# An audio tower kernel: the order of two ScalarE copies in one iteration of four

**Profiler page.** How to read it: one execution, slowest core, us unless ns; L and a number is a source line. 1 busy time by engine, 2 the same in 40 slices (tenths; PEclk the granted TensorE clock), 3 DMA queues, 4 the chain that set the end, 5 groups by cost and what they waited for, 6 DMA issues and landing times.

```text
span 1562.7 us, 30922 instructions
## 1 busy us (share of the span) xinstructions
PE 1452.6 (93%) x9278; PEld 1408.4 (90%) x9278; DVE 1107.0 (71%) x3107; ACT 964.0 (62%) x2133; POOL 1151.6 (74%) x935
## 2 busy tenths in 40 slices
PE   5899999899993399999999999999999999999996
PEld 4798888788882399999999999999999999999996
DVE  2589889788887367676666666676767676666764
ACT  1578777677773256565666656565666666565653
POOL 2137877677777378888888888888888888888885
PEclk7899999999997599999999999999999999999998
DMA  1356866445432244445454545445444545445443
GB/s 41 116 143 125 148 131 128 89 78 93 86 83 64 82 84 92 106 95 104 93 106 96 101 98 102 104 92 107 93 104 95 104 98 100 106 92 106 95 104 49
DMA packets 171976, 153.64 MB, mean 98 GB/s; under 512 B 56499, under 2 KB 148530, under 8 KB 171811
## 3 DMA queue, kind: packets, MB, share of 16 engines
q0 software_dynamic: 60160, 63.58, 25.7%
q1 hardware_dynamic: 111650, 88.08, 21.8%
HBM read 56.90 MB, written 58.49 MB: 74 GB/s over the span
## 4 chain that ended last, share of the span: by engine, by line
PE 65%; DMA 0%; issue 0%; POOL 0%; SPq 0%; DVE 0%; ACT 0%; POOLq 0%
PE ps_hid L1431 31%; PE ps_y L1442 21%; PE ps_y L1444 9%; PE ps_xT L1416 4%; POOL out L1330 0%; DMA xrow<-normalized_tokens,tab 0%; DMA tab<-slot_table 0%; SPq L1299 0%; SPq L1296 0%; DVE xmain_lo L1374 0%; SPq L1304 0%; ACT xmain_hi L1339 0%; DVE xrest_lo L1375 0%; SPq L1294 0%; POOL xrow L1318 0%
## 5 line engine op out<-in xcount | busy, mean ns | idle before, releaser
L1330 POOL DMA_INDIRECT out<-yrow,tab x276 | 438.3, 1588 | 124.3 <-issue 101.1
L1442 PE MATMUL ps_y<-wout,hid_hi 128*128 128x384 f32 x1656 | 483.4, 362 | 0.0
L1318 POOL DMA_INDIRECT xrow<-normalized_tokens,tab x276 | 384.4, 1393 | 100.7 <-issue 71.7
L1395 DVE SCALAR_TENSOR_TENSOR hid_lo<-ps_hid,hid_hi 128x384 fp32r<-128x384 f32 x552 | 308.0, 558 | 197.1 <-ACT hid_hi L1360 197.1
L1444 PE MATMUL ps_y<-wout,hid_lo 128*128 128x192 f32 x1656 | 414.6, 250 | 0.0
L1360 ACT ACTIVATE hid_hi<-ps_hid 128x384 fp32r<-128x384 f32 x552 | 271.7, 492 | 221.2 <-PE ps_hid L1431 221.2
L1444 PEld LDWEIGHTS ps_y<-wout,hid_lo 128*128 128x128 f32 x1656 | 316.4, 191 | 0.0
L1442 PEld LDWEIGHTS ps_y<-wout,hid_hi 128*128 128x128 f32 x1656 | 311.1, 188 | 0.0
L1043 POOL DMA_INDIRECT slot_table<-entry,idx x224 | 226.6, 1012 | 67.2 <-issue 66.6
L1368 ACT ACTIVATE yrow<-ps_y,tab 128x192 f32<-128x192 f32 x276 | 116.5, 422 | 160.0 <-PE ps_y L1444 158.6
L1431 PE MATMUL ps_hid<-xmain_hi,wmain_hi 128*128 128x384 f32 x552 | 187.5, 340 | 2.1 <-DVE xrest_lo L1375 2.1
(11 more groups left out here) (286 smaller groups left out, 2716.6 us busy)
## 6 DMA issues: line engine op xcount, KB each, us to landing
wrest<-wi_rest_all SPq DMA_DIRECT2D x92, 384.0 KB, 3.0
out<-h SPq DMA_DIRECT2D x64, 192.0 KB, 4.4
normalized_tokens<-xn SPq DMA_DIRECT2D x64, 192.0 KB
p<-in_x SPq DMA_DIRECT2D x127, 64.0 KB
wo_all<-in_L_ffn_wo SPq DMA_DIRECT2D x8, 576.0 KB
xrow<-normalized_tokens,tab POOLq DMA_INDIRECT x276, 3.3
out<-yrow,tab POOLq DMA_INDIRECT x276
normalized_tokens<-xn SPq DMA_DIRECT2D x64, 64.0 KB
```

What stands on the lines that cost most here:

```text
L1318: pool.indirect_dma_start(xrow[:, b % 3, j, :], None, xs_dram, bass.IndirectOffsetOnAxis(ap=tab[:, b % 4, j, 0:1].bitcast(I32), axis=0), b ...
L1330: pool.indirect_dma_start(out, bass.IndirectOffsetOnAxis(ap=tab[:, b % 4, j, 0:1].bitcast(I32), axis=0), yrow[:, b % 2, j, :], None, bound ...
L1395: dve.scalar_tensor_tensor(hid[1][:, f, :], ps_h[:, f % 3, 0:TB], 0.0, hid[0][:, f, :].bitcast(F32), ALU.max, ALU.subtract).then_inc(h_lo, 1)
L1442: pe.matmul(ps_y[:, j, 0:2 * D], slots_f[0], wout[:, b % 2, f, :, :].rearrange("p h d -> p (h d)"), start=(f == 0), stop=False)
```

**Timings so far.**

- median of 3 runs: 1563.49 us (1562.54 to 1564.4)
- profiled execution, its own time: 1564.44 us
- its span in the profile: 1562.7 us
- busy: TensorE: 1452.6 us (93%)
- busy: VectorE: 1107.0 us (71%)
- busy: ScalarE: 964.0 us (62%)
- busy: GpSimd: 1151.6 us (74%)
- granted TensorE clock, mean: 0.969 of full speed

**Computes.**

```python
patches = _unfold_patches(x)                       # 255 patches of 128 samples, 64 apart
h = einsum('bpk,ek->bpe', einsum('bpd,kd->bpk', patches, W1), W2) + b2
h = h + attention(_layernorm(h), memory, Wq, bq, Wk, bk, Wv, bv, Wo, bo)
h = h + moe(_layernorm(h), w_router, wi, wo)

def _layernorm(x, eps=1e-05):
    m = jnp.mean(x, axis=-1, keepdims=True)
    v = jnp.var(x, axis=-1, keepdims=True)
    return (x - m) / jnp.sqrt(v + eps)
```

**Modification.** On ScalarE the scaling of the patches becomes a function that is called ahead of the copy of `v`, as before, or, in iterations in which `routed(t, 7)` gives a group, behind it. The other engines' programs stay as they were.

```diff
+        def scaled_patches(n):
+            act.wait_ge(r_ready, n + 1)
+            wait(act, pt_tr, n)
+            for k in range(2):
+                ins = act.activation(pt[:, k, :], p[:, n % 4, k, :], ACT.Copy, scale=r1[:, k:k + 1])
+            ins.then_inc(pt_ready, 1)
+
...
-            if t < B:
-                n = t
-                act.wait_ge(r_ready, n + 1)
-                wait(act, pt_tr, n)
-                for k in range(2):
-                    ins = act.activation(pt[:, k, :], p[:, n % 4, k, :], ACT.Copy, scale=r1[:, k:k + 1])
-                ins.then_inc(pt_ready, 1)
+            deviating = routed(t, 7) is not None
+
+            if t < B and not deviating:
+                scaled_patches(t)
             if 0 <= t - 1 < B:
                 n = t - 1
                 act.wait_ge(v_mm, n + 1)
                 wait(act, pv_mm, n - 1)
                 act.activation(v[:, n % 2, :, 0:DX], ps_s[:, :, 0:DX], ACT.Copy).then_inc(v_cp, 1)
+            if t < B and deviating:
+                scaled_patches(t)
```

**Outcome.** Change in run time: -0.27%.

| | before | after |
|---|---|---|
| median of 13 runs each, taken in turn | 1564.4 us | 1560.28 us |
| ratio, 95% interval | | 0.9973 (0.9965 to 0.998) |
| span in the profile | 1562.7 us | 1558.3 us |
| busy: ScalarE | 964.0 us | 963.2 us |
| busy: GpSimd | 1151.6 us | 1150.8 us |

The kernel became 4.1 us faster, 0.27%. No engine does less work; only waits went. The diff moves later lines by 6 or 7, so that L813 of before is L819 of after.

What follows compares the result with a forecast made beforehand. The prediction took TensorE as nearly always busy in the attention stage, up to about 480 us, except waiting for v. Gains of 0.4 to 0.8 us in 13 occurrences, likeliest 6 us in all, gave 1557.5 us, from 1553 to 1561.

Steps and rivals of the forecast that it cites:

- `v` moves into ScalarE's idle time and the scores start early: Attention stage, deviating iteration: the 0.48 us copy of v fills ScalarE's idle time; scores are computed while ScalarE awaits r1.
- about half of the wait moves to `pT`, which leaves 0.8 us: Deviating iteration: of TensorE's 1.55 us wait, some 0.8 us is gained; the remaining half moves from v to pT.
- GpSimd takes 0.35 us of it back in the next iteration: Iteration behind the deviating one: GpSimd has only 0.46 us idle ahead of r1, so about 0.35 us is given back.
- 5 to 10 us: Total gain in the attention stage: 0.4 to 0.8 us for each of 13 occurrences, likeliest 6 us.
- the first two deviating iterations: First two of 14 occurrences: no sending ahead of r1, so the forecast had them bring nothing.
- The way to the other side: GpSimd paces all four iterations, gain waited away at r1, two early iterations cost 0.5 us each: 1564.5 us; no separate chance.

**Why the prediction was right, and where a term was too large.**

**The main cause.** The kernel became 4.1 us faster because TensorE no longer waits for the copy of `v` in the deviating iteration, the one in four in which GpSimd computes `r2` ahead of `r1`. That wait was 1.55 us in the first six groups of four sequences that have sends ahead of `r1`, and 1.12 us in five later ones. These 11 regular groups each became 0.43 to 0.47 us shorter (27.16 to 26.72 us in one). They did not become 1.55 us shorter: in the first six TensorE still waits 0.44 to 0.47 us for `pT`, and in all 11 GpSimd, which has four sends and `r1` to do in each iteration, holds `r1` back in the next one. With one send left out of that next iteration in both orders, which leaves slots of the expert table empty, the new order was worth 10.2 us (1547.94 against 1558.16 us) and not 4.1, and 0.83 to 0.86 us in 11 of the groups with sends.

**That `v` moves into ScalarE's idle time and the scores start early: right.** The copy starts 0.54 us behind the one ahead of it, when its product ends, and the scores wait for nothing. The Trainium skill, in "Perfetto Trace Analysis", section "Tensor Engine Instruction (MATMUL, LD_WEIGHTS)", calls ScalarE, VectorE and GpSimd strictly first in, first out. The trace before agrees: the product for `v` had ended at 219.16 us, but its copy started only at 220.74 us, behind a `pt` that waited 1.49 us for `r1`.

**That about half of the wait moves to `pT`, which leaves 0.8 us: right.** TensorE's interval over the deviating iteration, from the start of the transposes to the next start, went from 8.03 to 7.24 us, and in one of the later groups from 7.34 to 6.55 us.

**That GpSimd takes 0.35 us of it back in the next iteration: right in kind and in size, but the working was wrong and the size in part luck.** The next interval went from 6.27 to 6.62 us, and by the same amount in all 11 regular groups. The prediction got its 0.35 us as 0.8 less 0.46, the idle time of GpSimd ahead of `r1` in an ordinary iteration. The iteration right behind the deviating one has no such time. There the last send ended at 225.17 us and `r1` began at 225.27 us, and `r1` could follow by only 0.08 us (5.90 to 5.82 us after the `r1` before it). What kept the loss small is ScalarE, which the prediction left out: it used to reach the scaling of the patches 0.34 us after `r1` was ready (226.33 against 225.99 us), and now it waits 0.36 us for `r1`. So of the 0.79 us 0.08 are had from GpSimd and 0.34 from ScalarE, and about 0.37 remain, close to the 0.35 measured. The 0.46 us stand one iteration later, and there `r1` follows by the other 0.35 us (6.26 to 5.91 us).

GpSimd now has no idle time worth the name ahead of three `r1` in a row (0.01, 0.01 and 0.10 us, in intervals of 8.54, 5.82 and 5.91 us), and only the fourth, 6.45 us, has 0.59 us. At the first two it is GpSimd's own work that holds `r1`; at the third its sends and VectorE's `vare` end within 0.01 us of each other, and which of them would hold it alone was not tried. What follows from it was shown from two sides. With a send less the give-back was gone. And with `pT` copied early as well, a further wait taken from TensorE came back as a longer wait for `v`, and the kernel took 1561.63 us, at a ratio of 0.9969 against 0.9973.

**The term that was mis-sized: "5 to 10 us" for 13 groups, likeliest 6.** Measured are 4.1 us by the medians (3.1 to 5.5 by the interval), under that span, though inside the range of the predicted time. The likeliest 6 us are 0.46 us a group, and a regular group has just that; not every one of the 13 is regular. From the first `r2` to the last it is 403.42 us before and 399.11 us after, 4.31 us less, and the intervals between them add up so:

- 11 regular groups and the shorter last stretch (23.47 to 23.17 us) bring 5.25 us;
- the group with a single long gap on GpSimd brings nothing and takes back 0.69 us (33.29 to 33.98 us);
- the first two deviating iterations, in which nothing is sent ahead of `r1`, cost 0.12 to 0.13 us each (26.17 to 26.30 and 25.65 to 25.78 us). The prediction had them at nothing. There `r1` is not late: ScalarE, which used to scale the patches while the product for `v` was still running, now idles 0.54 us ahead of `v`, and `pT` and TensorE come later.

In the profiled executions what lies ahead of the first `r2` was also 1.2 us shorter and what lies behind the last 1.1 us longer. The diff touches neither, and the two all but cancel.

**The way to the other side, that GpSimd paces all four iterations and the whole gain is waited away at `r1`: no, but near.** GpSimd does take back 0.35 of 0.79 us, and what a further reordering of ScalarE gives to TensorE it takes back whole. The fourth iteration still has its 0.59 us of idle time. The two early iterations, at 0.5 us each in that forecast, cost a quarter of it.

**What to carry to other kernels.**

An instruction that is ready but queued behind one that waits for a slow engine is worth moving, and the next wait on the same engine tells how much of the stall is really had (here 0.79 of 1.55 us). Then look at the slow engine's own chain: its idle time ahead of the signal in each of the following iterations bounds what it can give. Here it had 0.10 and 0.46 us, and gave 0.08 and 0.35 us, which is all but 0.01 us of what the group gained. Read that idle time in the very iteration that follows and not in an ordinary one. Once the slow engine works without a gap a further reordering elsewhere need not pay; here it did not. To see which engine paces a loop, take a little of its work away in both orders and compare the two with each other, not with the kernel at the start: the control can move by itself, as it did here.

**What the runs showed of the hardware that was not expected.**

GpSimd stood still once for 5.15 us between two sends, in an iteration like all others, with nothing in the profile that it waited for. The kernel after stood still at the same send for 5.85 us, and the one with `pT` ahead for 6.06 us. GpSimd's timeline of the kernel after:

```profile
300.06 0.97 POOL L1049 DMA_INDIRECT slot_table<-entry,idx  x1 [0.31 <-issue]
306.89 0.98 POOL L1049 DMA_INDIRECT slot_table<-entry,idx  x1 [5.85 <-issue]
```

In the three profiles with 15 sends for a group it is not there: the longest such gap is 1.5 us. The send behind the gap is the one that those kernels leave out. In the kernel before it makes its group 33.29 us long where its neighbours take 26.5, and its absence is 6.8 us in the profiles, where leaving out a send made that kernel 8.8 us faster by the medians. What it is was not tried and stays open, and so does whether the 0.7 us by which it was longer in the kernel after belong to the change or to chance.

In each of the six kernels GpSimd's addition ahead of `r2` (L355, 128x8 elements) took 0.95 to 0.98 us in the six groups up to 269 us and 0.24 to 0.29 us in the later ones, at the same size. The deviating interval from `r1` to `r1` fell with it, from 8.54 to 7.86 us in the kernel before, and so did TensorE's wait for `v`, from 1.55 to 1.12 us. Why is open; the new order gained the same 0.43 to 0.47 us a group on either side.
